# Two row blocks of each image's convolution by minimal filtering, a ring of three PSUM banks, and x loaded into its padded plane

## The chip, the cores and the metric

The kernel runs on one core of a Trainium2 chip. The time is that of the device for the whole program, in microseconds (us); three runs of a kernel are taken, and the median is given.

## What is computed

x is 16 images of 256 channels and 56 x 56 pixels, in float32. Two layers follow each other, each with a group normalisation (32 groups, over all pixels of an image) and a residual:

```python
# layer 0: an involution; the nine tap weights come from x itself
t      = relu(bn(einsum('bchw,oc->bohw', gn(x), w1)))           # 64 channels
weight = einsum('bchw,oc->bohw', t, w2) + b2                    # 9 taps x 16 groups
x      = x + sum over the 9 taps of weight * shifted(gn(x))
# layer 1: a 3x3 convolution with binary weights, 256 -> 256 channels
x      = x + conv3x3(gn(x), scale * sign(weights))
```

The second layer's weights are +1 and -1 times one scale per output channel.

## The kernel before

Channels lie on the 128 partitions, two to each (`KT = 2`). An image is cut into `NB = 7` blocks of 8 rows; a padded row has 57 columns (`WP`), so a block is `WIDE = 456` columns wide, and `BLK = 448` without the padding. Everything is ordered by hand: each engine has its own program, and semaphores with absolute counts join them. Inside an image there are 7 steps, one per block `j`; images 2 to 15 run in a loop over pairs of images.

**Layer 0, block j.** TensorE computes the 64 hidden channels (`hidden`), then three weight tiles of three taps (`weight_tile`), and spreads each tap's weights over the 128 partitions into three PSUM banks (`broadcast`). VectorE multiplies them with the shifted plane `XN` (`products` row 0, 1 and 2, lines 742 to 749; `last_product` L757, `final_term` L763), and GpSimd adds the products up in seven additions into `X1` (line 436). ScalarE writes the high halves of hidden channels and tap weights, VectorE the low halves (L770, L777).

**Layer 1, blocks of the image before.** `X1` is normalised and written as the sum of two float16 halves into the padded plane `HL`. For each block and each `t` (one of the two channels of a partition) ScalarE writes the exact value into the PSUM bank `UP` (L534), for both `t` the high half into `HL` (L540), and VectorE subtracts: `low_half`, L785, one input in PSUM and one in SBUF, 448 columns, 14 times per image. TensorE runs 72 matmuls per block and output pair (`convolve`, L1023: 2 outputs x 2 inputs x 9 taps x 2 halves) into the banks `CONV` and `CONV + 1`, cut into six pieces that lie between the small matmuls of layer 0. VectorE scales and adds the residual (`residual`, L792), 14 times per image. SyncE stores block by block. A block's convolution runs two steps after its rows are split (`CONV_LAG = 2`).

**Start and end.** In image 0 (`early_step`) there is no convolution; TensorE takes some of the sums. The last image has nothing behind it: its whole convolution is done in the tail by minimal filtering (`part`, `join`, `low_parts`), from planes that GpSimd forms out of pairs of rows (L451), ScalarE rounds (L661) and VectorE completes (L922, both inputs in SBUF).

**Loads.** An image is loaded into `X`, `[P, 2, KT, PIX]`, in two DMAs of 128 rows of 12.5 KB; `normalise` (L502) reads `X` and writes the padded plane `XN`, of which there is one.

Of the kernel before, what the change touches and what calls it, by code (L numbers as in the profile page):

```python
# [29 lines left out]
P = 128  # L30
# [24 lines left out]
PIECES = 8  # L55
STEPS = 12
# [15 lines left out]
def program(nc, x, w1t, bn, w2t, b2_rows, conv_w, tap_sel, group_avg, identity, half_scale, low_mask, out):  # L72
# [23 lines left out]
    with ExitStack() as ctx:  # L96
# [14 lines left out]
        WZ = sb("WZ", [TPT * WROWS, 2, WT, WIDE], F16)  # L111
# [4 lines left out]
        SEL = sb("SEL", [TPT * WROWS, TPT, P], F16)  # L116
# [5 lines left out]
        ONES = sb("ONES", [P, 1])  # L122
        CSC = sb("CSC", [P, KT])

        JUNK = [sb("JUNK_X", [P, 2, KT * PIX // PIECES], F16), sb("JUNK_X1", [P, 2, KT * BLK], F16)]
# [14 lines left out]
        HID, WTILE, BCAST, UP, CONV = 0, 1, 2, 5, 6  # L140
        STAT = slice(WIDE, WIDE + 2)

        x_loaded = [sem(f"x_loaded{t}") for t in range(KT)]
# [32 lines left out]
        conv_done = sem("conv_done")  # L176
        final_done = sem("final_done")
# [62 lines left out]

        def inside(b, k):
# [19 lines left out]

        def rows4(ap):
            return ap.rearrange("p t (r c) -> p t r c", c=W)

        def conv_block(im, j):

            if j >= CONV_LAG:
                return (im.n - 1, 1 - im.parity, j - CONV_LAG) if im.before else None
            return (im.n - 2, im.parity, j + NB - CONV_LAG) if im.before2 else None

        def last_conv_block(im, j):

            if j >= 1:
                return conv_block(im, j - 1)
            return (im.n - 2, im.parity, NB - 1 - CONV_LAG) if im.before2 else None
# [7 lines left out]
        def norm_block(im, j):  # L283

            if j < NB - 2:
# [939 lines left out]
```

## Time and profile before

| what | value |
|---|---|
| median of 3 runs | 2034.89 us (2033.6 to 2035.11) |
| the profiled execution | 2033.95 us, span from first to last instruction 2032.1 us |
| TensorE (PE) busy | 97% of the span |
| VectorE (DVE) | 89% |
| GpSimd (POOL) | 82% |
| ScalarE (ACT) | 61% |
| DMA, mean over the span | 53 GB/s |

The shares are means over stages of different kinds: about 155 us of start, some 14 images in a steady pattern, and a tail of about 100 us. The steady image is what multiplies. In the tables below, busy time is the time in which an engine executes; idle time ahead of an instruction stands in brackets with the engine that ended it.

### The profile page before, as it was taken

What the parts mean: (1) busy time and instruction counts of PE and PEld (TensorE: products, weight loads), DVE (VectorE), ACT (ScalarE), POOL (GpSimd) and SP (SyncE); (2) the same over time, 40 slices, a digit from 0 to 9 for tenths busy, and PEclk for the clock granted to TensorE, in tenths of its full rate; (3) what the DMA queues carried; (4) which work ended last, traced back from release to release, by engine and by line L of the source; (5) the groups of instructions that cost most, each with busy time, mean ns of one, the idle gap of its engine ahead of it and who ended that gap; (6) DMA issues with size and microseconds to landing.
All of it is one profiled execution on the core that took longest, in us unless ns stands there. A gap on an engine that the chain in (4) does not pass through costs nothing.

```text
span 2032.1 us, 33186 instructions
## 1 busy us (share of the span) xinstructions
PE 1974.3 (97%) x10862; PEld 966.0 (48%) x10862; DVE 1814.4 (89%) x2101; ACT 1241.7 (61%) x2120; POOL 1672.7 (82%) x795
## 2 busy tenths in 40 slices
PE   7969999999999999999999999999999999999999
PEld 4434444444444444444444444444444444444455
DVE  6888999898999989999898999989899998999866
ACT  6867575665757567575665757566575765745431
POOL 3689888888888888888888888888888888888861
PEclk9979999999999999999999999999999999999999
DMA  4100202002020200202011020200202011000001
GB/s 182 64 1 19 91 29 91 19 29 93 28 92 28 91 30 28 91 28 92 30 36 80 28 88 28 91 28 28 93 28 91 28 65 54 28 28 28 28 37 55
DMA packets 36162, 108.08 MB, mean 53 GB/s; under 512 B 2960, under 2 KB 30704, under 8 KB 31984
## 3 DMA queue, kind: packets, MB, share of 16 engines
q1 hardware_dynamic: 35952, 105.55, 13.5%
q8 instruction: 99, 1.62, 0.3%
q14 instruction: 111, 0.91, 0.1%
HBM read 54.16 MB, written 51.38 MB: 52 GB/s over the span
## 4 chain that ended last, share of the span: by engine, by line
PE 79%; DVE 9%; issue 7%; ACT 3%; POOL 0%; DMA 0%; SPq 0%; DVEq 0%; ACTq 0%; POOLq 0%
PE PS L1023 60%; PE PS L989 5%; PE PS L1004 4%; PE PS L978 4%; PE PS L1162 3%; PE PS L1048 3%; ACT JUNK_X L465 2%; DVE WZ L777 1%; DVE PROD L742 1%; DVE PROD L744 1%; DVE HL L785 1%; DVE T L770 1%; ACT PS L534 1%; DVE PROD L746 1%; DVE X L792 1%
## 5 line engine op out<-in xcount | busy, mean ns | idle before, releaser
L1023 PE MATMUL PS<-HL,CW 128*128 128x456 f16 (+1 forms) x7560 | 1546.9, 354 | 2.1 <-DVE HL L785 2.0
L436 POOL TENSOR_TENSOR X<-X,PROD 128x912 f32<-128x912 f32 x630 | 1337.5, 2123 | 87.5 <-POOL X L436 44.8
L1023 PEld LDWEIGHTS PS<-HL,CW 128*128 128x128 f16 x7560 | 708.8, 97 | 722.3 <-issue 75.1
L523 ACT ACTIVATE WH<-PS,B,MASK 96x456 f16<-96x456 f32 x336 | 243.6, 725 | 311.5 <-PE PS L989 309.7
L465 ACT ACTIVATE JUNK_X<-X 128x784 f16<-128x784 f32 (+1 forms) x464 | 411.1, 888 | 17.4 <-POOL X L436 10.5
L742 DVE TENSOR_TENSOR PROD<-PS,XN 128x2736 f32<-128x2736 f32 x112 | 336.6, 3005 | 56.0 <-PE PS L1004 46.5
L436 POOL TENSOR_TENSOR X<-PROD 128x912 f32<-128x912 f32 x105 | 223.4, 2128 | 159.2 <-DVE PROD L742 159.2
L749 DVE TENSOR_TENSOR PROD<-PS,XN 128x1824 f32<-128x1824 f32 x112 | 230.1, 2054 | 65.0 <-PE PS L1004 53.0
L512 ACT ACTIVATE T<-PS,BNF 64x228 f16<-64x228 f32 x224 | 120.3, 537 | 251.1 <-PE PS L978 247.9
L777 DVE SCALAR_TENSOR_TENSOR WZ<-PS,B,WH 96x456 f16<-96x456 f32 x336 | 228.2, 679 | 21.7 <-ACT WH L523 21.3
L744 DVE TENSOR_TENSOR PROD<-PS,XN 128x1824 f32<-128x1824 f32 x112 | 229.4, 2048 | 1.9 <-POOL X L436 1.9
L534 ACT ACTIVATE PS<-X,NORM_UP 128x448 f32<-128x448 f32 x210 | 151.0, 719 | 91.8 <-DVE HL L785 73.3
L989 PE MATMUL PS<-T,W 128*96 128x456 f16 x672 | 189.1, 363 | 16.1 <-DVE WZ L777 13.4
L792 DVE SCALAR_TENSOR_TENSOR X<-PS,CSC,X 128x448 f32<-128x448 f32 x210 | 142.3, 678 | 10.1 <-PE PS L1023 6.4
L1004 PE MATMUL PS<-WZ,SEL 32*128 32x456 f16 x1008 | 125.0, 365 | 24.4 <-DVE PROD L742 10.1
L785 DVE TENSOR_TENSOR HL<-PS,HL 128x448 f16<-128x448 f32 x210 | 129.1, 615 | 3.7 <-ACT PS L534 3.7
L746 DVE SCALAR_TENSOR_TENSOR PROD<-PS,BACK,XN 128x912 f32<-128x912 f32 x112 | 129.4, 1155 | 0.0
L502 ACT ACTIVATE XN<-X,NORM_UP 128x896 f32<-128x896 f32 x112 | 125.8, 1124 | 1.5 <-DVE NORM_UP L712 1.5
L763 DVE SCALAR_TENSOR_TENSOR PROD<-PS,BACK,PROD 128x912 f32<-128x912 f32 x105 | 122.6, 1168 | 3.7
L757 DVE TENSOR_TENSOR PS<-PS,XN 128x912 f32<-128x912 f32 x105 | 117.2, 1116 | 3.6
L540 ACT ACTIVATE HL<-X,NORM_UP 128x896 f16<-128x896 f32 x105 | 118.2, 1126 | 0.0
L989 PEld LDWEIGHTS PS<-T,W 128*96 128x96 f16 x672 | 76.6, 123 | 81.6 <-DVE WZ L777 22.6
(81 smaller groups left out, 999.9 us busy)
## 6 DMA issues: line engine op xcount, KB each, us to landing
out_dram<-X SPq DMA_DIRECT2D x111, 448.0 KB, 2.9
X<-x_dram SPq DMA_DIRECT2D x30, 1568.0 KB, 9.9
X<-x_dram SPq DMA_DIRECT2D x4, 784.0 KB, 6.7
X<-conv_w_dram SPq DMA_DIRECT2D x1, 2304.0 KB, 11.9
out_dram<-X SPq DMA_DIRECT2D x2, 224.0 KB, 1.9
X<-w2t_dram SPq DMA_DIRECT2D x1, 144.0 KB, 7.2
SEL<-sel_dram SPq DMA_DIRECT2D x1, 72.0 KB, 6.7
GAVG<-group_avg_dram SPq DMA_DIRECT2D x1, 64.0 KB, 8.1
```

The source lines that it names most:

```text
L436: pool.tensor_tensor(acc, PROD[:, 0, :, :] if i == 1 else acc, PROD[:, k, :, :], ALU.add).then_inc(added, 2 if i == 1 else 1)
L465: act.activation(junk, src, func, accum_out=PART[:, kind, h, piece:piece + 1]).then_inc(sums_ready[kind], 1)
L523: act.activation(WH[:, buf, :], PS[0:TPT * WROWS, WTILE, 0:WIDE], ACT.Identity, bias=B2[:, 2, i:i + 1], scale=MASK[:, :]).then_inc(high_re ...
L534: act.activation(pixels_of_one(PS[:, UP, 0:WIDE]), pixels_of_one(X1[:, parity, t, wide_of(b)]), ACT.Identity, bias=bias, scale=scale).then ...
L742: dve.tensor_tensor(PROD[:, 0:3, :, :], weights(0, 3), shifted(j, 0, 3), ALU.mult).then_inc(prod_done, 3)
L744: dve.tensor_tensor(PROD[:, 3:6:2, :, :], weights(3, 2, 2), shifted(j, 3, 2, 2), ALU.mult).then_inc(prod_done, 2)
L749: dve.tensor_tensor(PROD[:, 6:8, :, :], weights(6, 2), shifted(j, 6, 2), ALU.mult).then_inc(prod_done, 2)
L777: dve.scalar_tensor_tensor(out=WZ[:, buf, i, :], in0=PS[0:TPT * WROWS, WTILE, 0:WIDE], scalar=B2[:, 1, i:i + 1], in1=WH[:, (buf + i) % 2, ...
L792: dve.scalar_tensor_tensor(out=packed, in0=pixels_of_one(PS[:, CONV + t, 0:WIDE]), scalar=CSC[:, t:t + 1], in1=pixels_of_one(X1[:, parity, ...
L989: ins = pe.matmul(PS[0:TPT * WROWS, WTILE, 0:WIDE], W2[:, h, TPT * WROWS * i:TPT * WROWS * (i + 1)], T[:, buf, :], start=h == 0, stop=h == 1)
L1004: ins = pe.matmul(PS[:, BCAST + r, 0:WIDE], SEL[rows, r, :], WZ[rows, buf, row, :], start=True, stop=True)
L1023: ins = pe.matmul(PS[:, CONV + o, rows], CW[:, t, k, P * o:P * (o + 1)], HL[:, h, t, tap_of(b, k)][:, rows], start=first, stop=last)
```

## The change

- Of an image's 7 blocks, blocks 4 and 5 (16 rows, 8 pairs of rows) are convolved by minimal filtering in row direction: four mixed planes of 8 rows replace 16 rows. Per output that is 4 units of 12 matmuls for two blocks, in place of 2 x 36. Blocks 0 to 3 and 6 stay direct. One image now takes 5 x 72 + 96 = 456 matmuls, in place of 504.
- The convolution is a list of 18 units (`UNITS`), each into the next of three PSUM banks (`THIRD`, the former `UP`, and the two of `CONV`). The 456 matmuls are dealt to the 7 steps by `CUTS`: 57, 58, 71, 79, 55 in steps 2 to 6, 68 and 68 in steps 0 and 1 of the image after.
- As `UP` is gone, ScalarE writes the exact value into an SBUF tile, `EXACT` (float32), and `low_half` subtracts from there: 9 subtractions per image over both `t`, seven of 896 columns and two of 1008 (five row ranges of the plane, counting the last, and the four mixed planes).
- GpSimd forms the four mixed planes (`mix`): ahead of the additions of blocks 2, 3 and 5, and after the fourth addition of block 4.
- VectorE puts the mixed units into the rows (`mixed_rows`): for each output four operations on PSUM with 448 columns, and one addition over 896 columns of SBUF, whose second operand `M1` ScalarE has copied out of PSUM (`copy_out`). Direct units: ten `residual` per image.
- `sum_rows` (the sums of weight rows for the mixed units) moves from the tail to step 3 of image 1.
- `X` is gone. x is loaded into the inner part of `XN`, of which there are now two, in rows of 56 values (224 B), in halves of 28 rows; `normalise` works in place. The upper half of image n + 2 is issued in step 4 of image n, the lower half of image n + 1 in step 0 of image n.
- The last three blocks are stored row by row (224 B) out of the padded `X1`.
- In the tail the mixed planes lie in the free `XN` plane and in `HL`; those in `HL` wait for the end of the convolution of image 14.

```diff
-        X = sb("X", [P, 2, KT, PIX])
-        XN = sb("XN", [P, KT, FLAT])
+        XN = sb("XN", [P, 2, KT, FLAT])
+        RAW = sb("RAW", [P, 2, KT, BLK])
+        M1 = sb("M1", [P, BLK])
+        MIX = sb("MIX", [P, 2, 3, KT, WIDE + 2], F16)
+        EXACT = sb("EXACT", [P, KT, (ROWS + 1) * W])
+        ROW_SUMS = sb("ROW_SUMS", [P, 2, KT, WT * KT * P], F16)
...
+        UNITS = ((DIRECT, 0, 0), (DIRECT, 0, 1), (DIRECT, 1, 0), (DIRECT, 1, 1), (DIRECT, 2, 0),
+                 (MIXED_UNIT, FOR_M2, 0), (MIXED_UNIT, FOR_M1, 0), (DIRECT, 3, 0), (MIXED_UNIT, FOR_M0, 0), (MIXED_UNIT, FOR_M3, 0),
+                 (DIRECT, 2, 1), (MIXED_UNIT, FOR_M2, 1), (MIXED_UNIT, FOR_M1, 1), (DIRECT, 3, 1), (MIXED_UNIT, FOR_M0, 1),
+                 (MIXED_UNIT, FOR_M3, 1), (DIRECT, 6, 0), (DIRECT, 6, 1))
+        NU, RING = len(UNITS), 3
+        CUTS = (0, 57, 115, 186, 265, 320, 388, 456)
...
+        SPLITS = ((0, 8), (8, 8), (16, 8), (24, 9), FOR_M2, FOR_M1, (47, 9), FOR_M0, FOR_M3)
...
+            def mix(n, parity, i):
...
+                pool.tensor_tensor(rows4(RAW[:, i % 2, :, :]), chunk_rows(parity, a), chunk_rows(parity, b),
+                                   ALU.add if i == 1 else ALU.subtract).then_inc(raw_ready, 1)
...
+                    for i in {2: (0,), 3: (1,), 5: (3,)}.get(j, ()):
+                        if im.before:
+                            mix(n - 1, 1 - parity, i)
...
+                        if (j, i) == (4, 4) and im.before:
+                            mix(n - 1, 1 - parity, 2)
...
-            def low_half(n, b, t):
-
-                if t == 0:
-                    dve.wait_ge(split_ready, n * NB + b + 1)
-                dve.wait_ge(up_ready, (n * NB + b) * KT + t + 1)
-                dve.tensor_tensor(pixels_of_one(HL[:, 1, t, inner(b)]), pixels_of_one(PS[:, UP, 0:WIDE]),
-                                  pixels_of_one(HL[:, 0, t, inner(b)]), ALU.subtract).then_inc(low_ready, 1)
+            def low_half(n, s):
+
+                dve.wait_ge(split_ready, n * NS + s + 1)
+                dve.wait_ge(up_ready, n * NS + s + 1)
+                dve.tensor_tensor(split_target(1, s), exact(s), split_target(0, s), ALU.subtract).then_inc(low_ready, 1)
...
+            def mixed_rows(n, parity, mix, o):
...
+                if mix == FOR_M1:
+                    ins = dve.tensor_tensor(rows, rows, rows_of_one(M1[:, :]).unsqueeze(2).to_broadcast([P, ROWS, 2, W]), ALU.add)
+                for odd in {FOR_M1: (), FOR_M2: (0, 1), FOR_M0: (0,), FOR_M3: (1,)}[mix]:
+                    scale = CSW[:, MINUS, o:o + 1] if mix == FOR_M2 and odd else CSC[:, o:o + 1]
+                    ins = dve.scalar_tensor_tensor(out=rows[:, :, odd, :], in0=pixels_of_one(PS[:, unit_bank(u), 0:WIDE]), scalar=scale,
+                                                   in1=rows[:, :, odd, :], op0=ALU.mult, op1=ALU.add)
...
+                    if 1 <= j < NB - 1 and im.before:
+                        low_half(n - 1, (None, 0, 2, 3, 4, 7)[j])
+                    if j == 0 and im.before2:
+                        mixed_rows(*there, FOR_M1, 1)
+                    if j == 5 and im.before:
+                        mixed_rows(*here, FOR_M2, 0)
...
+                    if j in (1, 4, 5) and im.before:
+                        low_half(n - 1, {1: 1, 4: 5, 5: 8}[j])
...
+                    if j == 5 and im.before:
+                        mixed_rows(*here, FOR_M1, 0)
...
+            def load_half(src, parity, half, loaded):
+
+                rows = H // 2
                 for t in range(KT):
-                    sp.dma_start(X[:, parity, t, :], src[:, t, :]).then_inc(x_loaded[t], 16)
...
+                    sp.dma_start(image_rows(parity, t, rows * half, rows),
+                                 src[:, t, rows * W * half:rows * W * (half + 1)].rearrange("p (r c) -> p r c", c=W)
+                                 ).then_inc(loaded[KT * t + half], 16)
```

## Rows read from the trace of the kernel before

**Rows 1.** The page, busy time and share of each engine.
```profile
PE 1974.3 (97%) x10862; PEld 966.0 (48%) x10862; DVE 1814.4 (89%) x2101; ACT 1241.7 (61%) x2120; POOL 1672.7 (82%) x795
```

**Rows 2.** Busy time by stretch: an image; length, then busy time (instructions) of each engine, TensorE's clock.
```profile
1058.20:1179.60 121.40, 120.44 (x675) 58.09 (x671) 111.04 (x131) 76.77 (x132) 104.32 (x50) 1.00 0.14 54
1301.00:1422.30 121.30, 120.35 (x671) 58.10 (x670) 110.92 (x128) 77.01 (x133) 104.28 (x50) 1.00 0.14 54
```

**Rows 3.** Groups of instructions by line and shape: busy, mean ns, idle before.
```profile
L1023 PE MATMUL PS<-HL,CW 128*128 128x456 f16 x6840 | 1429.6, 356 | 2.1 <-DVE HL L785 2.0
L792 DVE SCALAR_TENSOR_TENSOR X<-PS,CSC,X 128x448 f32<-128x448 f32 x210 | 142.3, 678 | 10.1 <-PE PS L1023 6.4
L785 DVE TENSOR_TENSOR HL<-PS,HL 128x448 f16<-128x448 f32 x210 | 129.1, 615 | 3.7 <-ACT PS L534 3.7
L534 ACT ACTIVATE PS<-X,NORM_UP 128x448 f32<-128x448 f32 x210 | 151.0, 719 | 91.8 <-DVE HL L785 73.3 <-DVE NORM_UP L712 16.1
L540 ACT ACTIVATE HL<-X,NORM_UP 128x896 f16<-128x896 f32 x105 | 118.2, 1126 | 0.0
```

**Rows 4.** TensorE in order of time: conv pieces and small matmuls of one step.
```profile
1062.90 1.72 PE L1023 MATMUL PS<-HL,CW 128*128 128x456 f16 x8
1064.45 0.55 PE L989 MATMUL PS<-T,W 128*96 128x456 f16 x2
1064.84 3.64 PE L1023 MATMUL PS<-HL,CW 128*128 128x456 f16 x18
1068.41 0.37 PE L1004 MATMUL PS<-WZ,SEL 32*128 32x456 f16 x3
```

**Rows 5.** VectorE in order of time: slots of L792, L777 and L785.
```profile
1027.40 0.69 DVE L792 SCALAR_TENSOR_TENSOR X<-PS,CSC,X 128x448 f32<-128x448 f32 x1
1028.00 0.68 DVE L777 SCALAR_TENSOR_TENSOR WZ<-PS,B,WH 96x456 f16<-96x456 f32 x1
...
1032.30 0.61 DVE L785 TENSOR_TENSOR HL<-PS,HL 128x448 f16<-128x448 f32 x1
1032.83 0.67 DVE L792 SCALAR_TENSOR_TENSOR X<-PS,CSC,X 128x448 f32<-128x448 f32 x1
```

**Rows 6.** GpSimd in order of time: first and last addition of a block, and the next.
```profile
1061.66 2.13 POOL L436 TENSOR_TENSOR X<-PROD 128x912 f32<-128x912 f32 x1 [2.15 <-DVE PROD L742]
...
1075.17 2.12 POOL L436 TENSOR_TENSOR X<-X,PROD 128x912 f32<-128x912 f32 x1 [0.16 <-POOL X L436]
1078.41 2.13 POOL L436 TENSOR_TENSOR X<-PROD 128x912 f32<-128x912 f32 x1 [1.11 <-DVE PROD L742]
```

**Rows 7.** GpSimd in the tail, in order of time: four pair planes twice.
```profile
1963.41 7.44 POOL L451 TENSOR_TENSOR PROD<-XN 128x912 f32<-128x912 f32 x4 [3.13 <-ACT XN L650]
1973.98 10.04 POOL L451 TENSOR_TENSOR PROD<-XN 128x912 f32<-128x912 f32 x4 [3.13 <-ACT XN L650]
```

**Rows 8.** VectorE in the tail, in order of time.
```profile
1937.46 1.49 DVE L909 TENSOR_TENSOR X<-CW 128x1536 f16<-128x1536 f16 x1
1938.99 2.75 DVE L911 TENSOR_TENSOR X<-X,CW 128x1536 f16<-128x1536 f16 x1
1941.78 0.96 DVE L913 TENSOR_TENSOR X<-X,CW 128x1536 f16<-128x1536 f16 x1
...
1974.10 10.89 DVE L922 TENSOR_TENSOR X<-PROD,X 128x912 f16<-128x912 f32 x4
...
1992.61 4.16 DVE L922 TENSOR_TENSOR X<-PROD,X 128x912 f16<-128x912 f32 x4
```

**Rows 9.** Line 436 alone: duration min/median/max.
```profile
L436 POOL TENSOR_TENSOR X<-X,PROD x630: 2102/2122/2703, 135.6 to 1938.2; 128x912 f32<-128x912 f32 x158
```

**Rows 10.** DMA issues: count, KB each, median us to landing.
```profile
out_dram<-X SPq DMA_DIRECT2D x111, 448.0 KB, 2.9
X<-x_dram SPq DMA_DIRECT2D x30, 1568.0 KB, 9.9
out_dram<-X SPq DMA_DIRECT2D x2, 224.0 KB, 1.9
```

**Rows 11.** Busy time by stretch near the start, columns as in rows 2.
```profile
90.00:100.00 10.00, 8.12 (x47) 4.70 (x45) 9.23 (x17) 8.22 (x14) 6.53 (x4) 1.00 0.51 217
130.00:140.00 10.00, 4.13 (x19) 1.74 (x18) 9.44 (x13) 4.23 (x9) 9.65 (x5) 0.50 0.00 1
```

More of the change, by code:

```diff
@@ L352, in _, with store @@
             sp.dma_start(WRAW, conv_w).then_inc(convw_loaded, 16)
-            load_image(x_dram[1], 1)
+            for half in range(2):
+                load_half(x_dram[1], 1, half, x_loaded)
+            def store(n, parity, b):
+                before, done = n * per_store(b), n * NU + STORABLE[b]
+                if not isinstance(n, int):
+                    before, done = sp.snap(sp.to_reg(before)), sp.snap(sp.to_reg(done))
+                if later(n):
+                    sp.wait_ge(stored[b], before)
+                sp.wait_ge(final_done, done)
+                target = image(out_dram, n)[:, :, cols_of(b)]
+                if b < CHUNK:
+                    sp.dma_start(target, X1[:, parity, :, cols_of(b)]).then_inc(stored[b], 16)
+                else:
+                    for t in range(KT):
+                        sp.dma_start(target[:, t, :].rearrange("p (r c) -> p r c", c=W), pixels_of_one(X1[:, parity, t, wide_of(b)])
+                                     ).then_inc(stored[b], 16)
@@ L890, in step @@
                     if im.here:
-                        last_product(g, j)
+                        last_product(g, parity, j)
                         if not early(g):
                             final_term(g, parity, PROD[:, SUMS - 1, :, :], LAST_TAP)
-                    if j >= 1 and im.before:
-                        low_half(n - 1, j, 0 if j == 1 else 1)
+                    if j in (1, 4, 5) and im.before:
+                        low_half(n - 1, {1: 1, 4: 5, 5: 8}[j])
+                    if j == 0 and im.before2:
+                        residual(*there, 3, 1)
+                        mixed_rows(*there, FOR_M0, 1)
+                    if j == 5 and im.before:
+                        mixed_rows(*here, FOR_M1, 0)
+                    if j >= 2 and im.before:
+                        residual(*here, *(None, None, (0, 0), (1, 0), (2, 0), (3, 0), (2, 1))[j])
+                    if second and j == 3:
+                        sum_rows()
                     if j == 0 and second:
@@ L969, in _, with hidden @@
         def _(pe):
-            def hidden(n, b):
+            def hidden(n, parity, b):
                 g = n * NB + b
@@ L1003, in broadcast @@
                     rows = slice(WROWS * r, WROWS * (r + 1))
-                    ins = pe.matmul(PS[:, BCAST + r, 0:WIDE], SEL[rows, r, :], WZ[rows, buf, row, :], start=True, stop=True)
+                    ins = pe.matmul(PS[:, BCAST + r, 0:WIDE], SEL[rows, :], WZ[rows, row, :], start=True, stop=True)
                 ins.then_inc(bcast_done, 1)
             tile_order = [(t, k, h) for t in range(KT) for k in CONV_TAPS for h in range(2)]
-            conv_order = [(o, t, k, h) for o in range(KT) for t, k, h in tile_order]
@@ L1012, in convolve @@
-            def convolve(n, b, begin, end):
-                for o, t, k, h in conv_order[begin:end]:
-                    first, last = (t, k, h) == tile_order[0], (t, k, h) == tile_order[-1]
-                    if first and o == 0 and isinstance(n, int) and (n, b) == (0, 0):
-                        pe.wait_ge(last_ready, EARLY)
-                    if o == 0 and (k, h) == tile_order[0][1:]:
-                        pe.wait_ge(low_ready, (n * NB + min(b + 1, NB - 1)) * KT + t + 1)
-                    if first and later((n * NB + b) * KT + o - 1):
-                        pe.wait_ge(final_done, (n * NB + b) * KT + o - 1)
-                    rows = inside(b, k)
-                    ins = pe.matmul(PS[:, CONV + o, rows], CW[:, t, k, P * o:P * (o + 1)], HL[:, h, t, tap_of(b, k)][:, rows],
-                                    start=first, stop=last)
-                    if last:
+            mix_order = [(t, k, h) for t in range(KT) for k in range(WT) for h in range(2)]
```

450 lines of the change are left out of this document (288 added, 162 removed).

## The prediction

> **What bounds the kernel now.** I read the page first, then the busy times of single images, then the instructions of VectorE and GpSimd in order of time. On the page TensorE is busy 97% of the span, VectorE 89%, GpSimd 82% [rows 1]. The stretches show that this holds for each steady image: one takes 121.4 us, and in it TensorE is busy 120.4, VectorE 111.0, ScalarE 76.8 and GpSimd 104.3 us, at full clock [rows 2]. So TensorE sets the pace. But the reader should see how close the two behind it are: if TensorE's share shrinks by 8%, it falls to where VectorE already stands. The question is what VectorE and GpSimd need after the change, not what TensorE saves.
>
> **The change, part by part, per steady image.**
>
> *TensorE.* Eighteen convolution matmuls take 3.57 us from start to start and eight take 1.55 [rows 4], so 0.194 to 0.198 us each; 48 fewer are 9.4 us less. TensorE then needs 121.4 - 9.4 = 112.0 us.
>
> *VectorE, its own work.* What goes: 14 L785 and 14 L792, at 0.53 and 0.60 us from start to start [rows 5], 15.8 us. 111.0 - 15.8 = 95.2 is left. What comes:
> - Nine subtractions, 8288 columns in all. The tail has the same operation (a float32 and a float16 operand from SBUF, a float16 result) on 912 columns: four of them took 4.16 us while GpSimd was idle, 1.04 each [rows 8]. So 8288 / 912 x 1.02 (less the overlap) = 9.3 us.
> - Ten residuals and eight operations of `mixed_rows` on PSUM, 18 x 0.60 = 10.8 us; two additions over 896 columns of SBUF, 2 x 1.0 us; a halved scale, 0.15.
> - Together 22.3 us: 117.5 us, 5.5 above TensorE's need.
>
> *GpSimd, its own work.* The seven additions of a block start 1061.66 and end 1077.29: 15.6 us, since each waits 0.16 us for the one ahead of it [rows 6]. With that gap a block needs 15.8 us, an image 110.3. The four mixes are nearest to the pair planes of the tail: 7.44 us for four of 912 columns [rows 7], so 1.83 for 896, with the gap 2.0: 8.0 more. 118.3 us. This too is above TensorE.
>
> *VectorE and GpSimd against each other.* This decides. Before, in the steady image, no VectorE operation had both inputs in SBUF: the subtraction had one in PSUM. Now eleven per image have both in SBUF (nine `low_half`, two additions of `M1`). The tail shows what such an operation does next to GpSimd: four L922 took 10.89 us, 2.72 each, while GpSimd did four L451 in 10.04, 2.51 each; alone they take 1.04 and 1.86 [rows 7, 8]. 4 x (1.04 + 1.86) = 11.6 against the 10.9 that passed: nearly one after the other. The same is to be seen with line 436: an L911 that has both inputs in SBUF took 2.75 us beside it and the like L913 0.96 after it had ended [rows 8], and the longest of 630 L436 took 2.70 where the median is 2.12 [rows 9]. So I cost two things:
> - VectorE waits until the addition in hand is done. GpSimd executes about 112 us of 121; a wait at a random moment is 0.92 x 2.12 / 2 = 1.0 us. 11 x 1.0 = 11 us. Bounds: 0 if each falls into a gap, 23 if each meets an addition that has just begun. I take the mean, as the moments differ. In step 5, with four of the eleven, the last two stand one behind the other, so the second waits a whole addition.
> - GpSimd is held off for the length of the operation, less the gap it would have had: 11 x 0.95 = 10.5 us.
>
> VectorE: 117.5 + 11 = 128.5 us. GpSimd: 118.3 + 10.5 = 128.8 us. Both are 7 us above the image of today. They also wait for each other (the additions of a block need row 0 of the products, the products of row 2 need the slots free), which adds about 1 us: **129.5 us per image**, 8.1 more.
>
> The Trainium skill, page "SBUF — State Buffer", section "Who interferes with whom", states this as a rule: a VectorE instruction with two SBUF inputs contends with a GpSimd instruction that reads SBUF, through a port pair that is locked for a whole instruction, and one with at most one SBUF input doesn't. By the rule the sum is the one above; without it the image would be the second rival's. The trace agrees, with 2.72 against 1.04 us.
>
> *ScalarE.* It loses 14 L534 (10.1) and 7 L540 (7.9) and gains 18 writes of 8288 x 2 columns at L540's rate, 1126 / 896 ns each [rows 3], 20.8 us, and two copies of 0.7: 76.8 - 18.0 + 22.2 = 81 us of 129. Not the bound.
>
> *The granted clock.* TensorE would be busy 112 of 129.5 us. In a stretch of the start it was busy 8.1 of 10 us and was granted 2.4 GHz; where it was busy 4.1 of 10 it was at 1.2 GHz [rows 11]. 87% is nearer to the first, so I cost the clock at nothing; each us at 1.2 GHz would cost half a us of matmuls.
>
> *Rows of 224 B.* An image's load was two rows of 12.5 KB per partition (9.9 us for 1568 KB) and becomes 14336 rows; three blocks' stores 6144 rows. No row of the trace has such a transfer. Nearest: stores of 448 and 224 KB, in rows of 1792 B, land after 2.9 and 1.9 us [rows 10]: 1.0 us for 128 rows. If bytes set this, an image's load takes 14 us; if the number of rows does, 112 us for the load and 48 for the stores. As a load has two steps (35 us) until it is needed and a DMA moves 1568 KB in 9.9 us, four times faster per byte than the row bound allows, I take the byte end, with some loss: 18 us, hidden in each image but the first. There ScalarE and VectorE wait for it: +8 us at the start. Both ends stay in the range (+3 and +100).
>
> The Trainium skill, page "DMA: Bandwidth & Descriptors", section "Specifications", asks for at least 512 B per transfer and says that below it the engine reads, modifies and writes. If that doubles the byte time, the first load takes 28 us, an estimate from that page, and the start costs 18 us in place of 8.
>
> *What is moved.* `sum_rows` was 1.49 + 2.75 + 0.96 = 5.2 us on VectorE in the tail [rows 8], beside the convolution of image 14 on TensorE, and cost nothing there. In step 3 of image 1 VectorE is the bound: +6 with a wait. The tail loses 8 matmuls of the convolution still to be done (144 become 136): -1. Planes in `HL` wait for the end of that convolution, but the first quarter's 96 matmuls (19 us) cover the 11 us that four planes took [rows 7, 8]: 0.
>
> **The sum**, against the profiled execution's 2033.95 us (the median of the runs is 0.9 above it): images 2 to 15, 14 x 8.1 = 113; image 1 from step 2 on, +5; `sum_rows` +6; start +8; tail -1. Together +131: **2165 us**, 6.5% slower.
>
> **The rivals.**
> - *Half the price* (chance 0.13). The holds lie in GpSimd's idle time ahead of a block and VectorE's waits in time that it idles anyway; both are near 124.5 us. For: the two engines are coupled, and whoever is ahead has slack. Against: the eleven lie in the middle or at the end of a step, when additions are queued. 14 x 3.1 + 2 + 6 + 8 - 1: +58, 2092 us.
> - *No contention that counts: faster* (0.12). The place is `low_half`, the price one wait. VectorE's own 117.5 and GpSimd's 118.3 us then bound an image of 119.5. 14 x -1.9 - 1 + 6 + 8 - 1 = -15: 2019 us. It decides if a two-SBUF operation costs VectorE under 0.35 us (121.4 - 117.5 over eleven) and GpSimd under 0.28. For: in the tail TensorE sets the pace and operations stand closer together than in a steady image, where the order may keep them apart. Against: L922, L911 and the longest L436 all show the wait, and additions are queued most of the time.
> - *Rows or pile-ups: slower still* (0.13). Step 5 holds four of the eleven operations, some 19 us of own work and 4 of waits; if GpSimd's lag from steps 2 to 5 meets the slots of row 2 there, or the rows of 224 B come late, an image takes 134 us. 14 x 12.6 + 8 + 6 + 20 - 1 = +209: 2243 us.
>
> That TensorE saves less than 48 matmuls' time would change nothing in the forecast, as it has 17 us of room.
>
> **How the numbers follow.** The forecast has a chance of 0.62 and a range of its own of 2125 to 2205 (126.7 to 132.3 us per image). The range of 8 in 10 reaches over the first rival and to the near part of the third: 2080 to 2225. Left out are the second (0.12) and the far part of the third (0.08). A measurement of this kernel can tell a change of about 0.2% (4 us) from none. Faster by more: 0.11, the second rival but for a small part; within: 0.02; slower: 0.87.
>
> **What would show it.** In the profile after: an image of 129 to 130 us; TensorE idle some 17 us in each, with full clock; `low_half` at a mean near 2.0 us in place of 1.0, the addition of `M1` the same; L436's successor with a mean of about 2.3 where it was 2.12; VectorE busy over 97% of an image, its waits counted in. I am wrong if `low_half` stays at 1.0 us (then the second rival), if VectorE idles over 5 us per image (then another wait bounds, such as ScalarE's halves or TensorE's broadcasts), or if loads land later than 30 us after issue.

## The result, and the profile after

| | before | after |
|---|---|---|
| median | 2035.0 us (4 runs beside it, 2033.6 to 2036.55) | 2214.55 us (4 runs, 2208.13 to 2216.78) |
| ratio | | **1.0877**, 95% interval 1.0851 to 1.0903 |
| span of the profiled execution | 2032.1 us | 2206.3 us |

Slower by 179 us, where 131 were forecast. The time lies 50 us above the 2165 that was given, outside the forecast's own range of 2125 to 2205 and inside the range of 8 in 10, which ended at 2225.

The page of the kernel after, busy time and share of each engine:

```profile
PE 1919.6 (87%) x10142; PEld 912.3 (41%) x10142; DVE 2052.5 (93%) x2133; ACT 1296.1 (59%) x2105; POOL 1937.4 (88%) x857
```

Against [rows 1], TensorE went from 97% to 87% and is no longer the pace. VectorE is now the busiest, with GpSimd close behind.

Busy times by stretch, columns as in [rows 2]: first the 13 images from the third to the last computation of an image's statistics (L846), then two of them alone:

```profile
230.34:1947.65 1717.31, 1509.66 (x8075) 705.12 (x8074) 1648.37 (x1677) 1044.27 (x1704) 1584.13 (x689) 0.97 0.24 49
...
891.20:1024.60 133.40, 116.55 (x621) 54.15 (x620) 128.56 (x129) 80.56 (x132) 124.63 (x55) 0.96 0.24 49
1024.60:1156.30 131.70, 114.25 (x624) 53.76 (x623) 126.58 (x129) 80.12 (x132) 118.96 (x53) 0.99 0.24 51
```

1717.31 / 13 = **132.1 us per image**; between the same marks the kernel before took 121.2. VectorE is busy 1648.37 / 13 = 126.8 of it and idle 5.3. Where the 174.2 us between the spans lie: +21.1 up to the third mark (230.34 against 209.29), 13 x 10.9 = +141.5 in the images, and +11.6 in the last image and the tail.

Groups of instructions by line and shape (busy us, mean ns of one, idle ahead), those that answer to [rows 3] and [rows 9] or are new:

```profile
L542 POOL TENSOR_TENSOR X<-X,PROD 128x912 f32<-128x912 f32 x630 | 1474.8, 2341 | 92.6 <-POOL X L542 44.2 <-DVE PROD L880 23.1 <-DVE PROD L885 1.6
L542 POOL TENSOR_TENSOR X<-PROD 128x912 f32<-128x912 f32 x105 | 228.0, 2171 | 52.7 <-DVE PROD L878 44.7 <-issue 8.0
L501 POOL TENSOR_TENSOR RAW<-X 128x896 f32<-128x896 f32 x60 | 131.7, 2195 | 0.0
L920 DVE TENSOR_TENSOR HL<-EXACT,HL 128x896 f16<-128x896 f32 x60 | 120.6, 2010 | 0.0
L947 DVE TENSOR_TENSOR X<-X,M 128x896 f32<-128x896 f32 x30 | 79.6, 2652 | 0.0
L920 DVE TENSOR_TENSOR HL<-EXACT,HL 128x1008 f16<-128x1008 f32 x30 | 67.3, 2242 | 0.5
L920 DVE TENSOR_TENSOR MIX<-EXACT,MIX 128x896 f16<-128x896 f32 x45 | 66.9, 1488 | 0.0
L1210 PE MATMUL PS<-MIX,CW 128*128 128x456 f16 x720 | 175.7, 393 | 46.2 <-DVE MIX L920 46.2
```

The eleven operations of VectorE with both inputs in SBUF took (120.6 + 67.3 + 66.9 + 79.6) / 15 = 22.3 us per image, where the forecast gave them 11.3 alone: **11.0 us of waiting**, 1.0 each. GpSimd's addition rose from 2.12 to 2.34 us in the mean. Line 542 alone, duration min/median/max, to be read beside [rows 9]:

```profile
L542 POOL TENSOR_TENSOR X<-X,PROD x630: 2102/2124/3670, 146.7 to 2116.0; 128x912 f32<-128x912 f32 x158
```

The median is where it was: at least half of the additions are not touched, and some are held for up to 1.5 us.

GpSimd is busy 1584.13 / 13 = 121.9 us of an image. With the 6.7 us of small gaps that the prediction counts between its operations (6.0 + 0.7), that is 128.6 us, an estimate. It leaves 3.5 us of the image, less than the 5.3 that VectorE idles.

Both engines in order of time, in the step that holds four of the eleven:

```profile
1028.87 1.79 POOL L501 TENSOR_TENSOR RAW<-X 128x896 f32<-128x896 f32 x1
1028.92 2.81 DVE L920 TENSOR_TENSOR HL<-EXACT,HL 128x1008 f16<-128x1008 f32 x1
...
1036.01 1.08 DVE L920 TENSOR_TENSOR MIX<-EXACT,MIX 128x896 f16<-128x896 f32 x1
1036.07 5.21 POOL L542 TENSOR_TENSOR X<-X,PROD 128x912 f32<-128x912 f32 x2 [0.16 <-POOL X L542]
...
1042.51 1.98 DVE L920 TENSOR_TENSOR MIX<-EXACT,MIX 128x896 f16<-128x896 f32 x1
1043.71 2.75 POOL L542 TENSOR_TENSOR X<-X,PROD 128x912 f32<-128x912 f32 x1 [0.16 <-POOL X L542]
1044.42 2.99 DVE L947 TENSOR_TENSOR X<-X,M 128x896 f32<-128x896 f32 x1
1044.55 4.17 PE L1210 MATMUL PS<-MIX,CW 128*128 128x456 f16 x12 [3.27 <-DVE MIX L920]
```

At 1028.9 VectorE's subtraction starts a moment behind GpSimd's mix and takes 2.81 us. At 1036.0 it is ahead of the addition: it takes its own 1.08, and two additions take 5.21 where two alone take 4.31 (before, at 1066.15). Whoever comes second waits. The last line shows where this lands: TensorE has stood for 3.27 us until the low half was there.

### The profile page after: what moved, and what is told of

The parts are those of the page before. It is cut to its first block and busy times, and to the rows that moved or that the text cites. A ratio compares the mean times of both kernels' runs of the same rounds, so it can differ in the third digit from the quotient of the medians.

```text
span 2206.3 us, 32754 instructions
## 1 busy us (share of the span) xinstructions
PE 1919.6 (87%) x10142; PEld 912.3 (41%) x10142; DVE 2052.5 (93%) x2133; ACT 1296.1 (59%) x2105; POOL 1937.4 (88%) x857
## 5 line engine op out<-in xcount | busy, mean ns | idle before, releaser
L542 POOL TENSOR_TENSOR X<-X,PROD 128x912 f32<-128x912 f32 x630 | 1474.8, 2341 | 92.6 <-POOL X L542 44.2
L1201 PE MATMUL PS<-HL,CW 128*128 128x456 f16 (+1 forms) x5400 | 1144.2, 358 | 39.3 <-DVE X L930 22.9
L1201 PEld LDWEIGHTS PS<-HL,CW 128*128 128x128 f16 x5400 | 507.8, 98 | 573.4 <-issue 113.9
L878 DVE TENSOR_TENSOR PROD<-PS,XN 128x2736 f32<-128x2736 f32 x112 | 336.0, 3000 | 26.1 <-POOL X L542 10.5
L542 POOL TENSOR_TENSOR X<-PROD 128x912 f32<-128x912 f32 x105 | 228.0, 2171 | 52.7 <-DVE PROD L878 44.7
L885 DVE TENSOR_TENSOR PROD<-PS,XN 128x1824 f32<-128x1824 f32 x112 | 229.4, 2048 | 12.4 <-PE PS L1187 10.6
L584 ACT ACTIVATE JUNK<-X 128x896 f16<-128x896 f32 x224 | 209.7, 938 | 22.8 <-POOL X L542 16.1
L1210 PE MATMUL PS<-MIX,CW 128*128 128x456 f16 x720 | 175.7, 393 | 46.2 <-DVE MIX L920 46.2
L584 ACT ACTIVATE JUNK<-XN 128x784 f16<-128x784 f32 x240 | 202.3, 845 | 4.8
L920 DVE TENSOR_TENSOR HL<-EXACT,HL 128x896 f16<-128x896 f32 x90 | 187.9, 2088 | 0.5
L1161 PE MATMUL PS<-XN,W 128*64 128x228 f32 x896 | 122.0, 396 | 14.8 <-issue 13.1
L501 POOL TENSOR_TENSOR RAW<-X 128x896 f32<-128x896 f32 x60 | 131.7, 2195 | 0.0
L1210 PEld LDWEIGHTS PS<-MIX,CW 128*128 128x128 f16 x720 | 72.1, 105 | 133.2 <-DVE MIX L920 41.7
```

The lines of the kernel that those rows point to most:

```text
L542: pool.tensor_tensor(acc, PROD[:, 0, :, :] if i == 1 else acc, PROD[:, k, :, :], ALU.add).then_inc(added, 2 if i == 1 else 1)
L584: act.activation(junk, src, func, accum_out=PART[:, kind, h, piece:piece + 1]).then_inc(sums_ready[kind], 1)
L878: dve.tensor_tensor(PROD[:, 0:3, :, :], weights(0, 3), shifted(parity, j, 0, 3), ALU.mult).then_inc(prod_done, 3)
L885: dve.tensor_tensor(PROD[:, 6:8, :, :], weights(6, 2), shifted(parity, j, 6, 2), ALU.mult).then_inc(prod_done, 2)
L920: dve.tensor_tensor(split_target(1, s), exact(s), split_target(0, s), ALU.subtract).then_inc(low_ready, 1)
L1201: return pe.matmul(PS[:, bank, rows], CW[:, t, k, P * o:P * (o + 1)], HL[:, h, t, tap_of(b, k)][:, rows], start=m == 0, stop=m + 1 == len( ...
```

## The experiments

All times in this table are from the profiled execution of each kernel but for the medians. "Image" is the mean of the same 13 images, "idle" is the image less VectorE's busy time in it.

| kernel | median us | ratio to before (95%) | image | VectorE busy | idle |
|---|---|---|---|---|---|
| before | 2035.0 | | 121.2 | 110.6 | 10.6 |
| after | 2214.55 | 1.0877 (1.0851 to 1.0903) | 132.1 | 126.8 | 5.3 |
| e1_before_exact_sbuf | 2133.96 | 1.0484 (1.0467 to 1.0502) | 128.1 | 124.1 | 4.0 |
| e2_m1_from_psum | 2206.26 | 1.0844 (1.0826 to 1.0862) | 131.4 | 123.1 | 8.4 |
| e3_low_half_one_sbuf_input | 2074.9 | 1.0202 (1.0185 to 1.0219) | 123.0 | 118.4 | 4.6 |
| e4_no_two_sbuf | 2089.87 | 1.0251 (1.0223 to 1.0279) | 124.4 | 116.5 | 7.9 |
| e5_long_rows | 2214.51 | 1.0888 (1.0870 to 1.0906) | 132.9 | 126.9 | 6.0 |
| e6_m1_early | 2233.65 | 1.0985 (1.0967 to 1.1003) | 133.8 | 123.8 | 10.0 |
| e7_one_input_probe | 2238.18 | 1.1003 (1.0968 to 1.1038) | 134.5 | 128.0 | 6.5 |
| e8_two_input_probe | 2237.85 | 1.1011 (1.0982 to 1.1039) | 133.9 | 128.3 | 5.6 |
| e9_probe_apart | 2317.16 | 1.1390 (1.1371 to 1.1409) | 139.7 | 135.1 | 4.6 |
| e10_before_one_input_probe | 2038.54 | 1.0018 (1.0008 to 1.0027) | 121.5 | 111.8 | 9.7 |
| e11_before_two_input_probe | 2050.03 | 1.0077 (1.0060 to 1.0094) | 122.0 | 116.8 | 5.2 |

**My theory:** VectorE's own work plus its waits for GpSimd's additions bound the image. **The rivals:** VectorE isn't the bound, but a wait of TensorE's queue or the rows of 224 B; or the second input in SBUF costs nothing.

### The one input alone, put into the kernel before (e1)

```diff
-                act.activation(pixels_of_one(PS[:, UP, 0:WIDE]), ...
+                act.activation(pixels_of_one(EXACT[:, :]), ...
...
-                dve.tensor_tensor(pixels_of_one(HL[:, 1, t, inner(b)]), pixels_of_one(PS[:, UP, 0:WIDE]),
+                dve.tensor_tensor(pixels_of_one(HL[:, 1, t, inner(b)]), pixels_of_one(EXACT[:, :]),
```

`WZ`, doubled before, has one buffer here, to make room for `EXACT`. It has one in the kernel after too, which the list of the change does not name.

> The kernel before, with one part of the change alone: the exact value of a split goes to an SBUF tile instead of the PSUM bank, so that each of the 14 subtractions per image has both inputs in SBUF (the tap weights' tile WZ has one buffer in place of two, to make room, as in the changed kernel). If VectorE and GpSimd hold each other off, each subtraction waits about 1.0 us and then holds GpSimd off for half a us: VectorE 111 + 14 = 125 us per image, above TensorE's 121.4, so 2080 to 2115 us, with a mean of line 785's successor of 1.4 to 1.6 us. If the changed kernel is slow for another reason (rows of 224 B, its ring, its order), this stays at 2035 us.

Measured 2133.96 us. The groups of e1 that answer to L436 and L785:

```profile
L437 POOL TENSOR_TENSOR X<-X,PROD 128x912 f32<-128x912 f32 x630 | 1406.1, 2232 | 86.6 <-POOL X L437 49.4 <-DVE PROD L745 12.0 <-DVE PROD L764 2.4
L786 DVE TENSOR_TENSOR HL<-EXACT,HL 128x448 f16<-128x448 f32 x210 | 340.9, 1624 | 4.1 <-ACT EXACT L535 4.1
```

Same algorithm, same matmuls; one operand moved from PSUM to SBUF. Each subtraction went from 0.615 [rows 3] to 1.624 us, 1.01 us of waiting (the shortest took 0.614, so the operation by itself is no slower), and the kernel lost 4.8%. The single buffer of `WZ` shows no cost on VectorE, which waits 15.2 us ahead of `WZ` over the 13 images, before and in e1 alike, always for ScalarE. The time came out above the expectation's 2080 to 2115, because the expectation let VectorE fill its image and it idles 4.0 us of it. This number comes back below.

### The waits taken out of the kernel after (e3, e2, e4)

e3 leaves out the low halves and puts an operation with one SBUF input in the place of `low_half`:

```diff
-                dve.tensor_tensor(split_target(1, s), exact(s), split_target(0, s), ALU.subtract).then_inc(low_ready, 1)
+                flat = EXACT[:, :, 0:W * count]
+                dve.tensor_reduce(flat, flat.unsqueeze(3), mybir.AxisListType.X, ALU.add).then_inc(low_ready, 1)
```

> The changed kernel in which low_half is an operation of as many columns with a single SBUF input (a reduction over one element, in place in the tile of exact values), so the low halves of the convolution's input are left out; all else as it was. Contention: nine of eleven waits go, 8 to 9 us per image, 2075 to 2105 us, the operation's mean falls from 1.9 to about 1.0 us and the additions' from 2.34 to about 2.15. If the coupling of the engines, the clock or the small rows make the kernel slow: above 2180 us.

Measured 2074.9 us, 140 less than after, at the low end of what was expected. Its groups:

```profile
L542 POOL TENSOR_TENSOR X<-X,PROD 128x912 f32<-128x912 f32 x630 | 1366.2, 2169 | 87.4 <-POOL X L542 45.3 <-DVE PROD L880 17.9 <-DVE PROD L885 1.6
L922 DVE TENSOR_REDUCE EXACT<-EXACT 128x896 f32<-128x896 f32 x105 | 112.7, 1074 | 0.0
```

The same number of columns now takes 1.07 us each and GpSimd's addition falls to 2.17: 77% of the loss (1 - 39.9 / 179.5) went with the second SBUF input of nine operations.

e2 takes the other two away: `M1` isn't copied out; VectorE adds it from PSUM, and the unit that reuses the bank waits for that.

```diff
-                for odd in {FOR_M1: (), FOR_M2: (0, 1), FOR_M0: (0,), FOR_M3: (1,)}[mix]:
+                for odd in {FOR_M1: (0, 1), FOR_M2: (0, 1), FOR_M0: (0,), FOR_M3: (1,)}[mix]:
...
-                        if kind == MIXED_UNIT and b == FOR_M3:
-                            pe.wait_ge(copied, n * KT + o + 1)
-                        elif later(n * NU + u - RING + 1):
+                        if later(n * NU + u - RING + 1):
```

> The changed kernel without the copy of M1: two operations per output read the unit from PSUM, so two of the eleven two-SBUF operations are gone, the result is the same. Contention: each took 2.65 us and becomes 1.2, and GpSimd is held 2 us less: 2.5 to 3 us per image, 2165 to 2185 us. If the wait is not what costs: no change or slower (the unit M3 must now wait for VectorE in place of ScalarE's copy), 2210 to 2235 us.

Measured 2206.26, which neither expectation had (2165 to 2185, or 2210 to 2235): VectorE's busy time fell by 3.7 us per image, but the image by only 0.7. Two waits of e2 in order of time show where the rest went:

```profile
1037.70 3.97 PE L1200 MATMUL PS<-MIX,CW 128*128 128x456 f16 x12 [4.53 <-DVE X L940]
1042.45 3.01 DVE L873 TENSOR_TENSOR PROD<-PS,XN 128x2736 f32<-128x2736 f32 x1 [3.69 <-PE PS L1177]
```

The unit waits 4.5 us for VectorE to empty its bank. TensorE's queue is in order, so the broadcasts of layer 0 behind it are late too, and VectorE then waits 3.7 us for those. In the kernel after, ScalarE's `copy_out` frees the bank.

e4 is e2 and e3 together, with no operation of two SBUF inputs left.

> e2 and e3 together: no VectorE operation with two SBUF inputs is left in a steady image (the low halves of the convolution's input are left out). Contention: VectorE's and GpSimd's own 117.5 to 118.3 us then bound an image of 119.5 to 121, and the start costs 7 more than before: 2025 to 2055 us. If something else holds it: above 2100 us.

2089.87, a miss: GpSimd's addition is back at 2.125 us and VectorE at 116.5 us of work, as my own-work sum says (117.5), but the image takes 124.4, because e2's wait is there again. So **neither version with less or no contention reaches the kernel before** (123.0 and 124.4 us). The forecast's second rival had 119.5 us per image; VectorE's 116.5 us with the least idle time that any of these profiles shows, 4.0, are 120.5 (an estimate), hardly under the 121.2 of before, and start and `sum_rows` come on top.

e6 tried to repair e2 by doing the first `M1` addition right behind `M2`'s, earlier in step 5.

```diff
+                        mixed_rows(*here, FOR_M1, 0)
...
-                    if j == 5 and im.before:
-                        mixed_rows(*here, FOR_M1, 0)
```

> e2 with one thing moved: VectorE adds unit M1 of the first output right behind M2, ahead of the products of row 2, so that TensorE's unit M3, which goes into M1's bank, does not wait. A complete kernel. In e2 TensorE waited 61 us for that and VectorE 61 us for TensorE's broadcasts behind it. If this wait is what e2 gave away: 3 to 4 us per image less than e2, 2150 to 2170 us. If VectorE's own work and its waits for GpSimd bound it all the same: within 10 us of e2, 2196 to 2210 us.

2233.65, both expectations missed, and slower than e2. The first of TensorE's waits in e6, over the images (us in all, times, longest):

```profile
PE PS L1199 <- DVE MIX L915: 68.6, 13, 5.6
```

The bank came free early, but the low half of the next mixed plane now lay behind it on VectorE, and TensorE waits 68.6 / 13 = 5.3 us per image for that. VectorE still waits 58.1 us for the broadcasts, where in e2 it was 50.3. The wait changed its name.

### The rows of 224 B (e5)

```diff
-                    sp.dma_start(image_rows(parity, t, rows * half, rows),
-                                 src[:, t, rows * W * half:rows * W * (half + 1)].rearrange("p (r c) -> p r c", c=W)
+                    begin = WP * (rows * half + 1) + 1
+                    first = half * (PIX - rows * WP)
+                    sp.dma_start(XN[:, parity, t, begin:begin + rows * WP], src[:, t, first:first + rows * WP]
...
-                        sp.dma_start(target[:, t, :].rearrange("p (r c) -> p r c", c=W), pixels_of_one(X1[:, parity, t, wide_of(b)])
+                        sp.dma_start(target[:, t, :], X1[:, parity, t, wide_of(b)][:, 0:BLK]
```

> The changed kernel with each load of half an image as one run of 6.4 KB per partition instead of 28 rows of 224 B, and the last three blocks stored as one run of 1792 B per partition (x then lies in the wrong columns and the last blocks go out with their padding, so the output is not the reference's; all instructions of the engines are the same; the first load waits about 1 us for the cleared border). If the small rows only cost the start: 5 to 8 us less, 2205 to 2211 us, images of 132 us as before. If late loads or stores stretch the images: 2170 us or less.

DMA issues of the kernel after, then of e5 (count, KB each, median us to landing):

```profile
XN<-x_dram SPq DMA_DIRECT2D x64, 784.0 KB, 8.9
```

```profile
XN<-x_dram SPq DMA_DIRECT2D x64, 798.0 KB, 5.7
```

Long rows land 3.2 us sooner and the first mark of the kernel comes 5.9 us earlier (18.3 against 24.2 us), but the median is the same, 2214.51, and not the 2205 to 2211 that were expected: the images were 0.8 us longer each in that execution. A few us at the start are below what this kernel's images vary by. Of a cost of the short rows in the image, these runs show nothing.

### How much is a us of VectorE worth, before and after (e7, e10)

The probe is one more operation on VectorE that nothing waits for: a sum over a 112-column tile of its own, one SBUF input, 0.255 us, seven times per image.

```diff
+                    if im.before and j > 0 or im.before2:
+                        dve.tensor_reduce(DUM[:, :], DUM[:, :].unsqueeze(2), mybir.AxisListType.X, ALU.add)
```

> The changed kernel with one more small VectorE operation in each step behind the products of row 1, 112 columns, one SBUF input, 0.2 us, 104 in all. If VectorE is the bound: 104 x 0.2 = 15 to 25 us more, about 2233 us. If TensorE or GpSimd is: 0 to 8 us more.

> The kernel before with 105 sums of a 112-column tile (one SBUF operand) on VectorE behind the products of row 1, 1.8 us more work per image. In the kernel after, this work came through at nine tenths. If the kernel before is bound by TensorE with about 10 us of VectorE's image idle, at most a third of the 27 us come through: 2035 to 2045 us. If VectorE bounds it already: 2055 to 2062 us.

After: 104 probes, 26.5 us of work, +23.6 us (2238.18), nine tenths; the intervals of the two ratios allow 0.6 to 1.3. Before: 105 probes, 26.7 us, +3.9 us (2038.54 beside 2034.61; ratio 1.0018), about a seventh. So **VectorE's work sets the pace after and does not before**. This confirms what [rows 2] suggest: before, VectorE had 10.6 us of slack in an image; after, it has next to none, although its idle time there is still 5.3 us.

GpSimd stands just as near to the bound, and no run changes its work alone. In e7 it waits longer for VectorE: its idle time ahead of the first addition of a block, for the products of row 0, goes from 44.7 to 79.2 us in the whole kernel. So GpSimd follows VectorE there; whether a shorter addition would gain anything isn't shown.

### The wait by itself (e8, e9, e11)

The same probe as an addition of the tile to itself, both inputs in SBUF: at the place of e7 (e8), ahead of the products of row 1 (e9), and in the kernel before (e11).

```diff
-                        dve.tensor_reduce(DUM[:, :], DUM[:, :].unsqueeze(2), mybir.AxisListType.X, ALU.add)
+                        dve.tensor_tensor(DUM[:, :], DUM[:, :], DUM[:, :], ALU.add)
```

> The same probe with two SBUF inputs (a sum of the tile with itself), the same columns and the same 0.2 us by itself. By contention each now waits for the addition in hand, 0.9 to 1.1 us: the probe's mean is about 1.2 us and the kernel 90 to 120 us slower than e7, 2320 to 2350 us. Without contention it is the same as e7.

> The kernel after with the same 104 additions of a 112-column tile to itself on VectorE (both operands in SBUF) as in the run with the two-input probe, but put ahead of the products of row 1, whose one operand is in PSUM, and no longer directly ahead of a low half. If each operation with two SBUF operands waits for GpSimd's addition afresh unless one stood directly before it, the probes take about 0.8 us each and the low halves stay at 2.1 us: 104 x 0.8 = 83 us on VectorE, the bound, so 2280 to 2305 us. If instead the total is set by how VectorE and GpSimd keep step over a whole image (a wait taken at one place shortens a later one, wherever it stands), about 2240 us again, with low halves of 1.9 us. If the probes don't wait: 2235 us with probes of 0.26 us.

> The kernel before with 105 additions of a 112-column tile to itself (both operands in SBUF) at the same place: by the theory of contention the only operations of VectorE here that wait for GpSimd's additions, in a kernel that has slack on VectorE. Probes of 0.8 to 1.3 us (mean), some over 2 us, GpSimd's additions a little longer than 2.12 us, and a time of 2045 to 2090 us; if there is no contention, probes of 0.26 us and the time of the one-input run.

The probe's group in e10, then in e11:

```profile
L881 DVE TENSOR_REDUCE DUM<-DUM 128x112 f32<-128x112 f32 x105 | 26.7, 255 | 0.0
```

```profile
L881 DVE TENSOR_TENSOR DUM<-DUM 128x112 f32<-128x112 f32 x105 | 110.7, 1054 | 0.0
```

Beside GpSimd's additions an operation of 0.26 us takes 1.05 as soon as its second input is in SBUF. That is 84 us of waiting in the kernel before, and its time rose by only 11.5 us over e10, a seventh of it: each operation pays 0.80 us, not far from the 1.0 of after, but the waits fall into VectorE's slack. Its idle time ahead of the products goes from 6.7 to 2.3 us per image.

In e8, the kernel after with this probe, it directly precedes most low halves. The total stayed at e7's 2237.85, against an expected 2320 to 2350. The groups of e7, then of e8:

```profile
L922 DVE TENSOR_TENSOR HL<-EXACT,HL 128x896 f16<-128x896 f32 x60 | 127.6, 2127 | 0.0
L949 DVE TENSOR_TENSOR X<-X,M 128x896 f32<-128x896 f32 x30 | 75.5, 2515 | 0.0
```

```profile
L922 DVE TENSOR_TENSOR HL<-EXACT,HL 128x896 f16<-128x896 f32 x60 | 107.9, 1798 | 0.0
L1062 DVE TENSOR_TENSOR DUM<-DUM 128x112 f32<-128x112 f32 x104 | 83.3, 801 | 0.0
L949 DVE TENSOR_TENSOR X<-X,M 128x896 f32<-128x896 f32 x30 | 61.1, 2038 | 0.0
```

56.8 us more in the probes, 43 less in the low halves (with the forms not shown) and `M1`: the wait moved from the operation behind into the probe. In order of time it looks like this in e8:

```profile
1023.01 5.86 POOL L544 TENSOR_TENSOR X<-X,PROD 128x912 f32<-128x912 f32 x2 [0.16 <-DVE PROD L884]
1023.42 0.26 DVE L1062 TENSOR_TENSOR DUM<-DUM 128x112 f32<-128x112 f32 x1
1023.61 1.08 DVE L922 TENSOR_TENSOR HL<-EXACT,HL 128x896 f16<-128x896 f32 x1
```

VectorE is in first and the low half right behind it doesn't wait again. e9 tests that reading by placing the same probes apart from the low halves:

```profile
L1058 DVE TENSOR_TENSOR DUM<-DUM 128x112 f32<-128x112 f32 x104 | 133.6, 1285 | 0.0
L1058 DVE TENSOR_TENSOR DUM<-DUM x104: 260/1404/2200, 153.4 to 2211.2; 128x112 f32<-128x112 f32 x104
L922 DVE TENSOR_TENSOR HL<-EXACT,HL 128x896 f16<-128x896 f32 x60 | 111.4, 1856 | 0.0
L922 DVE TENSOR_TENSOR HL<-EXACT,HL 128x1008 f16<-128x1008 f32 x30 | 81.2, 2708 | 0.5
```

2317.16 us, 79 more than e7, for 104 x 1.03 = 107 us of new waiting (1.285 - 0.255), while low halves and `M1` together stay where e7 has them (334 us against 336). The expectation was 2280 to 2305; the probe's wait was 1.03 where 0.55 was put in, so the direction is settled and the size was low. Two rivals fall: that the probes don't wait, and that the two engines' step evens such waits out wherever they stand (2240). How much of the 79 us the waits cost and how much the place is less sure. The probes now also stand ahead of the products of row 1, and GpSimd's idle time for those goes from 30.6 us in e8 to 105.0; no one-input probe was put there.

Of the lines above, the second has the probe's shortest, median and longest time. The probe takes between its own 0.26 and 2.20 us: a wait of nothing up to 1.94 us, never more than one addition of 2.12.

The Trainium skill, page "SBUF — State Buffer", section "Who interferes with whom", says that whichever engine issues first holds the shared ports for its whole instruction and the other blocks fully. The runs agree: a mean wait of 1.01, 1.03 and 0.80 us in e1, e9 and e11 lies near half of a 2.12 us addition and the longest near the whole of it, which is what a wait for the end of an instruction in progress gives.

## Why the prediction was right, and where not

**The bound (right).** The forecast had VectorE and GpSimd within 0.3 us of each other, both above TensorE. e7 and e10: VectorE's work counts at about nine tenths after and at a seventh before.

**TensorE's 112.0 us (near).** It is busy 1509.66 / 13 = 116.1 us, some of it at a lower clock (below). The 4 us too few did no harm, as other engines set the pace.

**VectorE's own 117.5 us (near).** Of the 126.8 us busy, 11.0 are waiting, so 115.8 are its own. e4, with nearly the same work and no contention, shows 116.5 busy.

**Waits of VectorE, 11 x 1.0 us (right in sum).** 11.0 us measured. The parts differ: 2.01 for a low half of a direct block, 1.49 for one of a mixed plane, 2.65 for the addition of `M1`, for which I had also put 2.0. It stands directly behind a low half, the pile-up that I had named.

**GpSimd held 10.5 us (right).** 42 additions x 0.22 + 7 x 0.05 + 4 mixes x 0.36 = 11.0 us from the groups, against 2.12, 2.12 and 1.83 us undisturbed.

**"They also wait for each other, which adds about 1 us" (the step that failed).** VectorE idles 5.3 us in an image, not 1. This is 13 x 2.6 = 34 of the 43 us by which the profiled execution exceeds the sum (132.1 - 129.5 = 2.6; the sum had 128.5 for VectorE, of which 126.8 came, so the own work was even a little high). A run of the kernel before with one edit gives the size: in e1 VectorE idles 4.0 us as soon as it sets the pace, and in none of the thirteen profiles of the table does it idle less. The waits of VectorE in the 13 images of after, in us, times, longest:

```profile
DVE X L930 <- PE PS L1201: 14.0, 13, 3.2
DVE PROD L878 <- POOL X L542: 8.7, 10, 0.9
DVE PROD L878 <- issue: 8.3, 16, 1.4
DVE T L906 <- ACT PS L630: 6.0, 5, 1.9
```

No single one explains it: residuals that wait for TensorE, 14.0 us; products that wait for GpSimd's slots or for issue, 17; low activations for ScalarE, 6; with the smaller ones 3.7 us per image, and the rest are gaps below what the view lists. e2, e4 and e6 show one mechanism behind it, TensorE's queue in order: a convolution unit that waits for VectorE holds the broadcasts behind it, for which VectorE then waits. That the 5.3 us of after come from this chain (3.27 us of TensorE for a low half at 1044.55) is argued from the timeline: for broadcasts VectorE waits only 9.9 us there, 0.8 per image. In e3 the operations in the place of the low halves end sooner. There the residuals' wait falls from 14.0 to 2.9 us, but that for broadcasts rises from 9.9 to 22.2, and the idle time only goes from 5.3 to 4.6 us. The waits change places and their sum hardly moves; what sets the sum stays open.

**The clock at nothing (open).** The prediction expected full clock. It was 0.97 over the images, 1.00 before. Stretches of 4 us of after:

```profile
907.20:911.20 4.00, 0.84 (x5) 0.20 (x3) 3.96 (x4) 0.73 (x1) 3.76 (x3) 1.00 0.00 0
911.20:915.20 4.00, 3.88 (x12) 1.62 (x13) 4.00 (x4) 0.00 (x0) 3.84 (x2) 0.57 0.01 2
```

TensorE was busy 0.84 of 4 us, and in the next 4 us its clock was near 1.2 GHz (0.57) while it was busy all the time. An image at 0.96 took 133.4 us, one at 0.99 took 131.7. Whether the lower clock makes the image longer or a longer wait makes the lower clock isn't told apart by any run. The idle time doesn't need it: e1 has its 4.0 us at a clock of 1.00 over the images.

**Start +8 (right), `sum_rows` +6 and image 1 +5 (near).** The first mark comes 7.5 us later. The span up to the third is 21.1 us longer, 19 were given. `sum_rows` in image 1, VectorE in order of time:

```profile
201.63 1.92 DVE L958 TENSOR_TENSOR ROW_SUMS<-CW 128x1536 f16<-128x1536 f16 x1
203.58 2.74 DVE L960 TENSOR_TENSOR ROW_SUMS<-ROW_SUMS,CW 128x1536 f16<-128x1536 f16 x1
206.36 2.74 DVE L962 TENSOR_TENSOR ROW_SUMS<-ROW_SUMS,CW 128x1536 f16<-128x1536 f16 x1
209.03 2.20 DVE L964 TENSOR_SCALAR CSW<-CSC 128x2 f32<-128x2 f32 x3
```

9.6 us on the bounding engine, not 6: both operations of L960 and L962 waited (2.74, like L911 in [rows 8]), and the three small scales took 2.2 us, which the prediction hadn't counted. One of the three took 2.06 us and the others 0.16, where before all three took 0.16 (L915). It has one SBUF input, so a second input may not be the only way into such a wait; no run follows this up.

**Rows of 224 B (right to take the byte end).** A load of 784 KB, a quarter of an image in 3584 rows, lands 8.9 us after issue, where the row bound gives 28. The Trainium skill's page "DMA: Bandwidth & Descriptors", section "Specifications", with its read-modify-write below 512 B, led to an estimate of 18 us at the start if that doubles the byte time. 7.5 were measured. The time to landing is 1.6 times that of e5's long rows (8.9 against 5.7 us); it holds more than the moving of bytes, so whether the byte time doubled isn't told. One part is the issue itself. SyncE issuing the first four loads, after, then e5:

```profile
0.75 11.16 SPq L412 DMA_DIRECT2D XN<-x_dram  x4
```

```profile
1.70 2.01 SPq L414 DMA_DIRECT2D XN<-x_dram  x4
```

**Tail -1.** The last image and the tail cost +11.6, an image's 10.9 and 0.7 more.

**The rest of the miss.** 36.2 us in the images (10.9 - 8.1, 13 times), 4.5 in the last stretch, 2.1 at the start: 42.8 above the sum. The median of the runs lies 8.3 us above the span of the profiled execution; that of before lay 2.9 above its own.

**The rivals.** Half the price (2092) and no contention (2019) are refuted by e1, e3 and e11, which show the wait and its price, and by e7, by which the waits lie on the bound. The third, 134 us per image and 2243 us, is nearer to the result than the forecast is: 28 us off against 50. Its pile-up in step 5 is there (L920 and L947 one behind the other, 4.97 us), but the prediction had put a price on that wait already; its late rows aren't there.

**What would show it.** The mean of `low_half` is 1.89 us (2.0 given), the addition of `M1` 2.65 (2.0), GpSimd's addition 2.34 (2.3), TensorE's idle time 16.0 us (17), the image 132.1 (129 to 130). The last sign failed: VectorE is busy 96.0% of an image and not over 97%, and it idles 5.3 us, above the 5 at which the prediction would call itself wrong and another wait the bound. By e7 VectorE's work sets the pace all the same; the sign marks the same step that failed, the time the engines wait for each other.

## What to carry to other kernels

When an edit moves an operand of VectorE from PSUM to SBUF beside a busy GpSimd, count that operation at its own time plus half of the GpSimd instruction that runs beside it (1.0 for 2.12 us here), and count what GpSimd loses in return. Ask first whether VectorE has the slack: 84 us of waits cost 11.5 us where TensorE set the pace, and 107 cost up to 79 where VectorE did. Less work on the bounding engine is worth only the distance to the next engine, and VectorE never filled its time as the bound: take its idle time from a run in which it sets the pace (here 4.0 to 6.5 us of 128 to 140, in e1, after and the probes), not from a guess. Before a wait is removed on an in-order queue, look at what then is in front: three of the edits here (e2, e4, e6) took work or waits off VectorE and got a wait on TensorE in their place.

## What was not expected of the hardware

- The wait works in both directions within one kernel: a subtraction ahead of an addition takes its own 1.08 us while two additions take 5.21, and one behind takes 2.81.
- A short operation with two SBUF inputs directly ahead of another takes over its wait (e8: +56.8 us in the probes, -43 us behind them, no change in the total against the one-input probe); put apart, it waits on its own account (e9: 1.03 us each, +79 us).
- In e11 VectorE's probes waited 84 us in sum, but GpSimd's additions kept their 2.12 us (2124 ns in e10 and e11): an operation of 0.26 us seems to fit into the 0.16 us gaps between additions and delays them too little to show.
